# Spread products ahead of the norms on VectorE, and GpSimd's scaling by quarters

**Profile.** One profiled execution on the slowest core, in us unless ns is written; L12 is line 12 of the kernel. 1 busy time (PEld: TensorE's weight loads), 2 busy tenths in 40 slices (PEclk: granted clock), 3 DMA queues, 4 the chain that ended last, 5 costly groups with the idle time before them and its releaser, 6 DMA issues.

```text
span 2368.0 us, 60969 instructions
## 1 busy us (share of the span) xinstructions
PE 2020.8 (85%) x25792; PEld 1219.2 (51%) x25792; DVE 1304.9 (55%) x3229; ACT 967.7 (41%) x1580; POOL 429.9 (18%) x134
## 2 busy tenths in 40 slices
PE   4987988699899878654986999999999999999996
PEld 2335743345434334351333676666666666666665
DVE  5553144533433355414446766776766777677763
ACT  0332424222122212220333656556656656655653
POOL 0000000000000000022004333333332342342340
PEclk9897987789999978666897999999999999999998
DMA  8000100000000010021010000000000000000000
GB/s 237 1 1 27 38 7 1 19 19 28 10 1 1 1 36 1 1 81 27 18 43 2 2 29 22 3 29 19 5 29 12 13 29 12 13 29 12 12 2 11
DMA packets 45058, 52.21 MB, mean 22 GB/s; under 512 B 5248, under 2 KB 38992, under 8 KB 43776
## 3 DMA queue, kind: packets, MB, share of 16 engines
q1 hardware_dynamic: 43776, 46.32, 6.5%
q0 software_dynamic: 1024, 2.10, 0.3%
HBM read 44.67 MB, written 3.74 MB: 20 GB/s over the span
## 4 chain that ended last, share of the span: by engine, by line
PE 59%; DVE 19%; ACT 9%; issue 9%; POOL 1%; SPq 1%; DMA 0%; POOLq 0%; DVEq 0%; ACTq 0%
PE double L1666 4%; PE mixed L821 4%; PE single L1446 4%; ACT arena L1153 4%; PE double L711 4%; PE single L679 4%; PE double L1487 3%; PE double L728 3%; PE mixed L847 3%; PE mixed L1514 3%; PE single L1442 2%; PE double L1484 2%; DVE arena L962 2%; PE double L1482 2%; DVE arena L958 2%
## 5 line engine op out<-in xcount | busy, mean ns | idle before, releaser
L1235 POOL TENSOR_TENSOR arena<-arena 128x2048 f32<-128x2048 f32 x48 | 217.8, 4538 | 587.8 <-DVE arena L958 587.8
L1889 DVE TENSOR_REDUCE mx<-single 128x2 f32<-128x512 f32 (+1 forms) x320 | 207.9, 664 | 171.1 <-PE single L1446 168.7
L2179 ACT ACTIVATE arena<-double 128x1024 f32<-128x1024 f32 (+1 forms) x160 | 148.6, 983 | 306.4 <-PE double L1495 306.4
L679 PE MATMUL single<-arena 128*128 128x512 f32 x384 | 212.5, 637 | 9.7 <-issue 6.0
L1248 POOL DMA_INDIRECT slots_in<-arena x16 | 15.5, 972 | 1016.1 <-DVEq L2036 1011.6
L1153 ACT ACTIVATE arena<-double 32x1024 f32<-32x1024 f32 x192 | 194.6, 1014 | 4.6 <-PE double L773 0.8
L1239 POOL TENSOR_TENSOR arena<-arena 128x2048 f32<-128x2048 f32 x48 | 172.8, 3621 | 76.1 <-DVEq L969 76.1
L957 DVE TENSOR_TENSOR arena<-single,arena 128x512 f32<-128x512 f32 x192 | 132.1, 688 | 98.4 <-ACT arena L1123 96.4
L1446 PE MATMUL single<-arena 32*128 32x256 bf16 (+1 forms) x640 | 136.2, 300 | 9.5 <-DVE mx L1889 4.5
L958 DVE TENSOR_TENSOR arena<-single,arena 128x512 f32<-128x512 f32 x192 | 130.7, 681 | 0.0
L1123 ACT ACTIVATE arena<-single 128x512 f32<-128x512 f32 x192 | 115.1, 600 | 32.6 <-PE single L679 30.5
(11 more groups left out here) (291 smaller groups left out, 3601.6 us busy)
## 6 DMA issues: line engine op xcount, KB each, us to landing
arena<-in_w SPq DMA_DIRECT2D x32, 256.0 KB, 3.1
arena<-relb_line SPq DMA_DIRECT2D x2, 3072.0 KB, 21.5
arena<-in_l_wqkv SPq DMA_DIRECT2D x6, 1024.0 KB, 5.0
arena<-in_l_wqkv SPq DMA_DIRECT2D x6, 512.0 KB, 3.4
arena<-in_l_wo SPq DMA_DIRECT2D x6, 512.0 KB, 3.9
arena<-in_w SPq DMA_DIRECT2D x16, 176.0 KB
arena<-in_l_w SPq DMA_DIRECT2D x6, 384.0 KB, 2.9
arena<-in_cb SPq DMA_DIRECT2D x1, 2016.0 KB
```

Source lines behind the costliest of these rows:

```text
L679: mm(bank[k % 2], xsT[:, j * P:j * P + P], wqk[:, 512 * c:512 * c + 512], start=True, stop=True).then_inc(pj_psum, 1)
L1235: gp.tensor_tensor(t1[:, j, :], t1[:, j, :], t2[:, j, :], ALU.add).then_inc(pool_step, 1)
L1889: v.tensor_reduce(mx[:, qt, 2 * hp:2 * hp + 2], bank[i % 2].rearrange("p (h k) -> p h k", h=2)[:, :, seen_keys(p, qt)], AX.X, ALU.max).the ...
```

**Old kernel.**

| | before |
|---|---|
| median of three (lowest to highest) | 2371.98 us (2365.57 to 2374.54) |
| the profiled execution, its span | 2370.18 us, 2368.0 us |
| TensorE matmul busy | 2020.8 us (85%) |
| VectorE busy | 1304.9 us (55%) |
| ScalarE busy | 967.7 us (41%) |
| POOL busy | 429.9 us (18%) |
| from 1330 to 1530 us, a stretch of the six layers: PE, DVE, ACT, POOL busy of 200 us | 186.55, 139.87, 124.83, 69.63 us |
| chain that ended last, by engine | PE 59%, DVE 19%, ACT 9%, issue 9% |

**Reference program.**

```python
q = l2norm(q) * qs                      # t / max(norm(t), 1e-12), over the 64 of a head
k = l2norm(k) * ksc
q = q * cos * scale + rotate_half(q) * sin * scale
k = k * cos * inv + rotate_half(k) * sin * inv
out = local_attention(q, k, v)          # softmax(8 q k, masked) v by windows of 32
out = out.transpose(0, 2, 1, 3).reshape(b, n, INNER)
return out @ Wo
```

**Change tried.** On VectorE the four products with the spread reciprocals leave `combine` and become a function of their own, which runs before the norms of the next step. On POOL the two products with the norms, of one token tile each (128x2048), become four of 128x1024, in the order in which `turn` reads them: c is the half of the heads, j the token tile. The wait of `turn` follows: every second group waits for its quarter.

```diff
 def turn(n, groups):
     for k in groups:
         j, a, c = GROUPS[k]
-        if k in (0, 2):
-            pe.wait_ge(qf_ready, ONE + 2 * n + j + 1)
+        if k % 2 == 0:
+            pe.wait_ge(qf_ready, ONE + 4 * n + 2 * c + j + 1)
...
-def combine(b, n):
+def spread_products(n):
     for k in range(4):
         dve.wait_ge(sp_psum, ONE + 4 * n + k + 1)
         dve.wait_ge(u3_ready, ONE + 8 * n + 8)
         dve.wait_ge(ya_psum, ONE + n)
         v.tensor_tensor(OT3[:, k:8:4, :], U3[:, k:8:4, :],
                         spread_bank[k].rearrange("p (i q) -> p i q", i=2), ALU.mult).then_inc(sp_done, 1)
+
+def combine(b, n):
     dve.wait_ge(ya_psum, ONE + n + 1)
...
     reciprocals(n)
+    spread_products(n)
     if with_next:
         norms(n + 1)
     combine(b, n)
...
 pool.wait_ge(rn_ready, ONE + n + 1)
-for j in range(TB):
-    pool.wait_ge(pool_step, 2 * n + j + 1)
-    gp.tensor_tensor(t2[:, j, :].rearrange("p (h d) -> p h d", d=LH),
-                     t1[:, j, :].rearrange("p (h d) -> p h d", d=LH),
-                     rn[:, j, :, None].broadcast_to([P, 2 * H, LH]), ALU.mult).then_inc(qf_ready, 1)
+
+pool.wait_ge(pool_step, 2 * n + 2)
+for c in range(2):
+    for j in range(TB):
+        dst, src = [w[:, j, :].rearrange("p (a c h d) -> p a c h d", a=2, c=2, d=LH)[:, :, c] for w in (t2, t1)]
+        by = rn[:, j, :].rearrange("p (a c h) -> p a c h", a=2, c=2)[:, :, c, :, None]
+        gp.tensor_tensor(dst, src, by.broadcast_to([P, 2, 8, LH]), ALU.mult).then_inc(qf_ready, 1)
```

**Outcome.** The edit cost 1.2% of the run time.

The changed kernel takes 2397.29 us (median of four, 2394.2 to 2402.61), the kernel before 2371.76 us. The ratio is 1.0124, with a 95% interval of 1.0100 to 1.0149: slower by 24 to 35 us.

What follows compares the result with a forecast made beforehand. The six-layer part was taken as a chain of 44.4 us steps bound by TensorE in program order; score maxima 1.6 us later despite the 1.1 us win, over 23 steps, make 37 us more: 2409 us, range 2388 to 2425.

Steps and rivals of the forecast that it cites:

- The change takes away the output product's wait of 1.10 us a step.: TensorE's output product would start when the value projection ends, near 1627.0, no longer waiting for VectorE's spread products: 1.1 us a step.
- POOL starts 4.1 us later.: With the norms behind the spread products on VectorE, POOL would start near 1631.3 instead of 1627.19.
- the 7.20 us that the sum carried over from two halves: POOL's products took 7.20 us before; the forecast gave the four quarters 1.8 us each, the last ending near 1638.5.
- The turns wait, and the maxima start 1.6 us later in spite of the earlier output product.: TensorE's transposes of q and k would wait for POOL's quarters, ending near 1639.4; score maxima near 1639.7 instead of 1638.05.
- POOL's end at 1634.4 was well ahead of the last turns, which ended at 1637.7: In the kernel before, POOL's products were said to finish well before TensorE's last transposes of q and k ended.
- TensorE follows with no wait that takes this up.: After the score maxima, TensorE would have no wait to absorb the 1.6 us delay of the step.
- 37 us in all, to 2409 us.: Over 23 steps that have a next one, 1.6 us each make 37 us; slower was given a chance of 0.84.

**Why the prediction was right, and what was off.**

The main cause of the slowdown is that the reciprocal norms come later. With the spread products ahead of them, VectorE finishes the norms about 3.6 us later after the reciprocal (POOL starts 7.59 us after its end instead of 3.95), POOL's scaling is no longer done when TensorE comes to turn q and k, and TensorE waits for it 53.4 us over the 23 steps that follow the first, where it had waited 0.3 us. With the same change and the norms left out, the kernel took 2340.5 us, 1.3% less than before; with them, 2397.3 us, 1.2% more. So the norms behind the products cost about 57 us against no norms at all, a little over twice the net loss.

Point by point:

- *The change takes away the output product's wait of 1.10 us a step.* Right, and too small: the stretch from the spread to the output product fell by 1.22 us a step, and the output product itself ran 3.73 instead of 4.20 us, since it no longer waits between its parts for the next of four products. The sum had left out the 0.47 us.
- *POOL starts 4.1 us later.* Measured 3.6 us later, counted from the reciprocal's end. Before, the first operation of the norms ran beside POOL's addition of t1 and t2 and ended with it (1624.07 and 1624.01 us in the sampled step): it took 904 ns as the median, against 188 ns in the changed kernel, where it comes after the addition has ended. So the norms had cost more in the old place than in the new one. The four quarters took 7.48 us, not the 7.20 us that the sum carried over from two halves; this small miss and the one of the start partly cancel.
- *The turns wait, and the maxima start 1.6 us later in spite of the earlier output product.* Right: in the sampled step 1.66 us, over all steps 1.36 us (3.05 lost less 1.69 won). One remark on the way there says too much: that POOL's end at 1634.4 was well ahead of the last turns, which ended at 1637.7. By the wait in the program the third of the eight turns is the first to need the second half, and it began near 1634.9, 0.5 us after POOL's end. The sum did not use this remark.
- *TensorE follows with no wait that takes this up.* Right: from the first maxima to the next spread 30.15 us before and 30.07 us after.
- *37 us in all, to 2409 us.* The median was 2397.3 us. The term that was mis-sized is the 1.6 us a step taken from one step: the mean over 23 steps was 1.27 us, 29 us; and in the profiled execution the first output product comes 5.3 us earlier, which the sum did not have. About 2.9 us of that lie in the first step (from POOL's start to the output product 40.9 instead of 43.8 us): a first quarter is ready sooner than a first half (the first turn starts 1.96 instead of 3.67 us after POOL), and from the spread to the output product it is 1.3 us less. The rest, 2.4 us, lies ahead of POOL's products, where the six profiled kernels differ by up to 15 us; it says nothing of the change.

That the quarters themselves might cost was not in the prediction. With POOL's quarters alone and VectorE's order of before the kernel took 2380.2 us, 0.5% over before; with two waits a step in TensorE's program instead of four it took 2371.1 us, no difference from before. In the changed kernel the quarters pay all the same: with the spread products ahead and halves kept, it took 2454.3 us.

**What to carry to other kernels.**

When an operation is moved ahead on an engine, whatever it passes is late by its whole length, and by what it waits for: here VectorE stood 1.89 us waiting for the spread and then ran the products before it came to the norms. Follow what was passed through the next engine to its reader, and compare that reader's slack with the delay before counting the wait that goes. Slack runs from the moment a piece is ready to the start of the first reader that needs that piece, not to the end of the last one. With POOL's quarters alone, in one step, the first quarter was done 3.3 us before its turn and the last 2.0 us. Against that stood POOL 3.6 us later and, through the win at the output product, the turns 1.7 us earlier, 5.3 us together. So 1.7 us of a step were won at one reader and 3.0 us lost at the other.

Cutting the late work in the reader's order gives back much of it: with the spread products ahead, halves took 2454.3 us and quarters 2397.3 us, since only eight of the 32 transposes stand behind the last quarter (1.09 us). What it cannot give back is the length of the late work as a whole: in the sampled step POOL's last quarter ended at 1646.39 us, and the turns that needed it began at 1646.45.

**What the runs showed that was not expected.**

- VectorE's smallest operations wait for POOL. A tensor_scalar on 128x2 took 1826 ns as the median in the changed kernel, against 170 ns before; in the sampled step it started at 1644.59 and ended at 1646.42 us, when POOL's last quarter ended at 1646.39. With the norms left out, the products with the spread reciprocals, which read one operand from PSUM, where TensorE had written the spread, ran beside POOL and kept their 0.68 us. The line of the tensor_scalar in the kernel before, then in the changed one (duration ns min/median/max by shape):

```profile
L1762 DVE TENSOR_SCALAR small<-small x20: 168/170/171, 1456.4 to 2310.7; 128x2 int32<-128x2 int32 x20
```

```profile
L1767 DVE TENSOR_SCALAR small<-small x19: 169/1826/1829, 1459.3 to 2287.2; 128x2 int32<-128x2 int32 x19
```

  The Trainium skill's page "SBUF — State Buffer" (Who interferes with whom) says that tensor_scalar can, when its operands meet certain conditions, enter a mode that takes the ports shared with GpSimd, and that the one that comes second is blocked until the first has finished, while an operation with one SBUF input outside these modes is not. The trace agrees on both, with 1826 ns for the one and 0.68 us for the other.
- A wait of TensorE can cost more than itself. With the spread products ahead and POOL's products in halves, in one step the turns waited 3.76 us, the next 1.60 us ran at a granted clock of 0.50, and two matmuls of a stage took 0.63 instead of 0.39 us. The length of one wait does not settle it: after 1.97 us the clock of the changed kernel stayed at 1.00 in the sampled step, but in another step with the same wait it was 0.50 from 1780 to 1782 us.
- Two more waits a step in TensorE's program, for products that were done 2 us or more ahead in one step, went with about 13 us of issue gaps in bursts of 128 small matmuls that have no part in those waits, and with roughly 9 us of time. That the waits cause the gaps is not shown.
